# Dividing the last tile's value matmuls and second gate product in an eight-core decoder kernel

### What is the reference?

```python
x = x + attention(layernorm(x))
x = x + cross_attention(layernorm(x), ctx_2048)
# mixture of 8 experts, two are chosen per token; this is the part that the change touches
xf = layernorm(x).reshape(-1, 256)
logits = xf @ router_w.T
topk_vals, topk_idx = jax.lax.top_k(logits, 2)
topk_weights = jax.nn.softmax(topk_vals, axis=-1)
gate = jax.nn.silu(jnp.einsum('nd,edf->enf', xf, w1))      # 8 experts, 128 columns each
value = jnp.einsum('nd,edf->enf', xf, w2)
expert_out = jnp.einsum('enf,efd->end', gate * value, w3)  # 256 columns per expert
out = x + sum over the two chosen experts of weight * expert_out
```

### What does the change do?

In the last tile TensorE makes values 0 before gates 1. Values 1 covers experts 4 and 5 alone; the outputs of experts 0 to 3 are made behind it, and then the values of experts 6 and 7 in bank L1 (`last_value`). VectorE's second product is divided in the same way: `hidden1` has 256 columns instead of 512, `last_hidden` has the other 256. The addition of expert 0 stands ahead of `hidden1`, and `last_hidden` stands behind the addition of expert 3. The outputs of experts 3, 4 and 7 lie in other banks (S1, O, L1 instead of L1, S1, O). On the transfer queue the slots have new numbers and the order is the same.

```diff
-    "hidden1": [191, 233, 272, 293],
+    "hidden1": [191, 233, 272, 294],
...
-    "expert_gate1": [167, 215, 250, 260],
-    "expert_value0": [172, 220, 251, 261],
+    "expert_gate1": [167, 215, 250, 261],
+    "expert_value0": [172, 220, 251, 260],
...
-    "expert_out": [177, 179, 182, 183, 226, 232, 238, 241, 253, 254, 255, 257, 263, 264, 265, 266],
+    "expert_out": [177, 179, 182, 183, 226, 232, 238, 241, 253, 254, 255, 257, 263, 264, 266, 267],
     "add_expert": [
         192, 193, 194, 196, 197, 200, 202, 203, 237, 239, 240, 244, 246, 249, 250, 251,
-        273, 274, 276, 277, 286, 288, 289, 292, 294, 295, 296, 297, 298, 299, 300, 301,
+        273, 274, 276, 277, 286, 288, 289, 292, 293, 295, 296, 297, 299, 300, 301, 302,
     ],
+    "last_value": [265],
+    "last_hidden": [298],
...
             if k == LAST:
-                return (S0, T0b, L0, L1, S1, T1b, L2, O)[e][:, 0:D]
+                return (S0, T0b, L0, S1, O, T1b, L2, L1)[e][:, 0:D]
...
-                for e in range(4):
+                for e in range(2 if (k, i) == (LAST, 1) else 4):
...
+            def last_value():
+
+                pe.wait_ge(added, E * LAST - 2)
+                for e in range(2):
+                    for kc in range(KC):
+                        last = nc.tensor.matmul(L1[:, e * P:(e + 1) * P], w2[:, kc, (E - 2 + e) * P:(E - 1 + e) * P], xnT[:, LAST % 2, kc, :],
+                                                start=kc == 0, stop=kc == KC - 1)
+                last.then_inc(vx_done, 1)
+
             def expert_out(k, pair):
 
-                pe.wait_ge(hh_ready, 2 * k + pair // 2 + 1)
+                pe.wait_ge(hh_ready, 2 * k + (0, 0, 1, 2 if k == LAST else 1)[pair] + 1)
                 if k == LAST:
-                    pe.wait_ge(added, E * k)
-                if pair == (3 if k == LAST else 0):
+                    pe.wait_ge(added, E * k if pair == 3 else E * k - 4)
+                    pe.wait_ge(sg_ready, 2 * k + (2 if pair else 1))
+                if pair == (2 if k == LAST else 0):
                     pe.wait_ge(dl_ready, k + 1)
...
             def hidden(k, i):
-                half = slice(i * HALF, (i + 1) * HALF)
+                columns = HALF // 2 if (k, i) == (LAST, 1) else HALF
+                half = slice(i * HALF, i * HALF + columns)
...
-                nc.vector.tensor_tensor(hh[:, half], sg[:, half], v_bank(k, i)[:], ALU.mult).then_inc(hh_ready, 1)
+                nc.vector.tensor_tensor(hh[:, half], sg[:, half], v_bank(k, i)[:, 0:columns], ALU.mult).then_inc(hh_ready, 1)
+
+            def last_hidden():
+
+                part = slice((E - 2) * P, E * P)
+                dve.wait_ge(vx_done, 2 * TILES + 1)
+                nc.vector.tensor_tensor(hh[:, part], sg[:, part], L1[:, 0:2 * P], ALU.mult).then_inc(hh_ready, 1)
```

More of the change, by code:

```diff
@@ L218 @@
     "load_ones": [0],
-    "store_k": [2, 7, 13, 31],
+    "store_k": [2, 7, 12, 28],
     "load_zeros": [1, 3, 4],
[L221 to L227, removed]
-    "expert_out": [177, 179, 182, 183, 226, 232, 238, 241, 253, 254, 255, 257, 263, 264, 265, 266],
+    "load_k": [5, 10, 16, 34],
+    "store_q": [6, 11, 18, 33],
+    "load_q": [8, 9, 14, 15, 21, 26, 35, 36],
+    "load_m": [13, 17, 20, 25, 31, 37, 38, 44],
+    "store_o": [19, 22, 27, 30, 39, 40],
+    "load_nd": [23, 24, 29, 32, 42, 43],
+    "store_out": [41, 45, 46, 47],
+    "expert_out": [177, 179, 182, 183, 226, 232, 238, 241, 253, 254, 255, 257, 263, 264, 266, 267],
     "add_expert": [
         192, 193, 194, 196, 197, 200, 202, 203, 237, 239, 240, 244, 246, 249, 250, 251,
-        273, 274, 276, 277, 286, 288, 289, 292, 294, 295, 296, 297, 298, 299, 300, 301,
+        273, 274, 276, 277, 286, 288, 289, 292, 293, 295, 296, 297, 299, 300, 301, 302,
     ],
+    "last_value": [265],
+    "last_hidden": [298],
 }
@@ L813, in _ @@
                     expert_value(u, 1)
+                for _ in due(slot, "last_value"):
+                    last_value()
                 for n in due(slot, "expert_out"):
@@ L1833, in _ @@
                     hidden(u, 1)
+                for _ in due(slot, "last_hidden"):
+                    last_hidden()
                 for n in due(slot, "add_expert"):
```

### What did one profiled run look like?

The page is one execution under the profiler, slowest core; times in us unless marked ns, Lnnn a source line. Parts: engine busy times, 40 slices in busy tenths (PEclk is TensorE's granted clock), DMA queues, the critical chain, the costliest instruction groups (busy, mean ns, idle before and its releaser), DMA issues.

```text
span 166.2 us, 3848 instructions; the slowest of 8 cores (163.7 to 166.2 us)
## 1 busy us (share of the span) xinstructions
PE 145.8 (88%) x1372; PEld 106.7 (64%) x1372; DVE 127.2 (77%) x330; ACT 104.9 (63%) x244; POOL 58.4 (35%) x101
## 2 busy tenths in 40 slices
PE   0598987785797999989999999999999999999990
PEld 0384845654465664565555799757688558989980
DVE  4364899999979999989999876899574754376473
ACT  3237889596174868699879487567397864904300
POOL 8200988693565739674502326301010000000000
PEclk9999999999569999999999999999999999999998
DMA  5799999451466337022323137500140001000000
GB/s 83 241 316 306 338 235 186 85 130 41 104 136 119 86 101 194 15 79 76 100 79 95 50 88 162 122 0 4 35 124 8 4 0 36 2 0 0 4 32 32
DMA packets 10657, 15.98 MB, mean 96 GB/s; under 512 B 1886, under 2 KB 8430, under 8 KB 9966
## 3 DMA queue, kind: packets, MB, share of 16 engines
q1 hardware_dynamic: 10350, 15.65, 36.1%
q10 hardware_dynamic: 288, 0.08, 0.2%
HBM read 11.49 MB, written 2.88 MB: 87 GB/s over the span
## 4 chain that ended last, share of the span: by engine, by line
PE 49%; DVE 18%; POOL 11%; DMA 7%; issue 6%; ACT 5%; SPq 3%; POOLq 0%; DVEq 0%; ACTq 0%
PE L L765 7%; PE O L691 7%; DMA vT<-in_ctxT 7%; PE L L739 7%; PE T L677 6%; DVE mx L1563 5%; PE S L651 5%; PE L L751 4%; POOL dd L1145 3%; PE S L739 2%; PE T L751 2%; PE S L539 2%; POOL q_tile L1244 1%; DVE rows L1493 1%; DVE rows L1481 1%
## 5 line engine op out<-in xcount | busy, mean ns | idle before, releaser
L1563 DVE TENSOR_REDUCE mx<-S 128x2 f32<-128x512 f32 x64 | 41.1, 682 | 5.5 <-PE S L651 5.3
L981 ACT ACTIVATE pr<-T 128x512 f32<-128x512 f32 x64 | 35.3, 595 | 5.2 <-PE T L677 4.7
L651 PE MATMUL S<-ks,qs 120*128 120x256 bf16 (+1 forms) x128 | 23.0, 274 | 2.0 <-DVE mx L1563 1.5
L677 PE MATMUL T<-qs,ks 123*128 123x256 bf16 (+1 forms) x128 | 22.6, 274 | 0.2
L651 PEld LDWEIGHTS S<-ks,qs 120*128 120x128 bf16 (+1 forms) x128 | 10.0, 98 | 10.1 <-DVE mx L1563 7.5
L691 PE MATMUL O<-pr,vaug 128*32 128x256 f32 x256 | 15.7, 383 | 0.0
L677 PEld LDWEIGHTS T<-qs,ks 123*128 123x128 bf16 (+1 forms) x128 | 10.6, 97 | 6.6 <-ACT pr L981 2.9
L765 PE MATMUL L<-w,e 128*128 128x256 f32 x54 | 13.6, 381 | 0.2 <-DVE e L1675 0.2
L1687 DVE SCALAR_TENSOR_TENSOR y_out<-L,wt,y_out 128x256 f32<-128x256 f32 x24 | 11.6, 482 | 1.7 <-PE L L765 0.4
L739 PE MATMUL L<-xnT,w 128*128 128x128 f32 x96 | 11.7, 277 | 0.0
L751 PE MATMUL L<-xnT,w 128*128 128x128 f32 x96 | 11.5, 276 | 0.0
(11 more groups left out here) (217 smaller groups left out, 298.6 us busy)
## 6 DMA issues: line engine op xcount, KB each, us to landing
w<-in_w SPq DMA_DIRECT2D x3, 1024.0 KB, 13.8
ks<-k_parts SPq DMA_DIRECT2D x12, 192.0 KB
qs<-q_parts SPq DMA_DIRECT2D x8, 288.0 KB
k_parts<-c_part SPq DMA_DIRECT2D x12, 64.0 KB, 2.1
q_parts<-q_part SPq DMA_DIRECT2D x12, 64.0 KB, 2.0
o_scratch<-o_sb SPq DMA_DIRECT2D x6, 128.0 KB, 1.8
num_den<-o_scratch SPq DMA_DIRECT2D x12, 64.0 KB
ks<-y_out SPq DMA_DIRECT2D x3, 192.0 KB, 5.9
```

Source lines behind the costliest of these rows:

```text
L651: last = nc.tensor.matmul(s_bank[h % 2][:, qc * D:(qc + 1) * D], qs[0:max_row(b % RING), b % RING, HEADS[h], qc * P:(qc + 1) * P], ks[0:ma ...
L677: last = nc.tensor.matmul(t_bank[h % 2][:, lc * D:(lc + 1) * D], ks[0:max_row(b % RING) + PARTS, b % RING, HEADS[h], lc * P:(lc + 1) * P], ...
L981: nc.scalar.activation(pr[:, h // 4, h % 4, :, :].rearrange("p l q -> p (l q)"), t_bank[h % 2][:], ACT.Exp, scale=SCALE_X).then_inc(exp_do ...
L1563: nc.vector.tensor_reduce(mx[:, b, 2 * HEADS[h]:2 * HEADS[h] + 2], s_bank[h % 2][:].rearrange("p (c l) -> p c l", c=2), AX_X, ALU.max).the ...
```

### What were the times without the change?

| | |
|---|---|
| time, median of 3 runs | 168.08 us (167.55 to 168.48) |
| the profiled execution's own time | 167.96 us |
| its span on the slowest core (core 6) | 166.2 us |
| spans of the 8 cores | 163.7 to 166.2 us |
| busy, share of the span | TensorE 88%, VectorE 77%, ScalarE 63%, GpSimd 35% |
| start of the last expert-output matmuls (bank O) | 161.48 us |
| start of the last addition | 163.44 us |
| issue of an output store to its landing | 1.7 us |

### Faster or slower?

Faster: a run takes 0.62% less time than it did.

| | before | after |
|---|---|---|
| median of 22 runs of each | 168.4 us (167.41 to 170.23) | 168.03 us (166.15 to 169.97) |
| ratio after to before, with 95% interval | | 0.9938 (0.9909 to 0.9967) |
| the profiled execution's own time | 167.96 us | 166.15 us |
| its span on the slowest core | 166.2 us (core 6) | 164.4 us (core 2) |
| spans of the 8 cores | 163.7 to 166.2 us | 163.3 to 164.4 us |

The ratio leaves out disturbed runs, which are in the medians; so it says more than the two medians do. By it the kernel after is 0.62% faster (0.33% to 0.91%); of the 168.08 us that the prediction started from, that is 1.0 us (0.55 to 1.5 us).

What follows compares the result with a forecast made beforehand. The prediction took TensorE, then VectorE's fixed-pitch chain of additions, to set the end: 1.15 us earlier start minus 0.4 us for products gives 0.75 us, counted as 0.7, so 167.4 us, range 166.8 to 168.1 us.

Steps and rivals of the forecast that it cites:

- The start of the chain: Last tile's expert additions: chain starts about 1.15 us earlier, from 0.93 us of value matmuls and a 512-column product no longer ahead.
- The products inside the chain: VectorE, last tile: two 256-column products now lie between additions, estimated at 0.2 us each, 0.4 us together.
- TensorE: Last tile: TensorE does not hold the last addition; experts 6 and 7 stall a tenth at most, outputs ahead of additions.
- The first product in time: VectorE, last tile: the first product, now behind values 0 at about 155 us, is done well before.
- The way to a slower kernel: Costlier TensorE-VectorE hand-overs: `last_hidden` late, TensorE idle about 1.5 us before experts 6 and 7; about 168.9 us; slower 0.05.
- The time: Whole kernel: 0.75 us gained, 0.7 counted, 167.4 us; over 0.5% faster 0.39, within 0.5% 0.56, slower 0.05.
- the PSUM surcharge: VectorE's two products inside the addition chain: input from PSUM, taken into the estimate of 0.2 us each.

### Why was the prediction right, and where it missed?

The main cause of the measured outcome: with the values of experts 6 and 7 moved behind the outputs of experts 0 to 3, eight recorded matmuls leave the stretch ahead of the first expert output. It starts 0.90 us earlier, counted from the last tile's first gate matmul (6.33 us instead of 7.23 us), the eight additions that follow one another start 1.12 us earlier, and the last starts 0.85 us earlier (11.36 us instead of 12.21 us). With the values and the second product undivided again and the rest of the change kept, the last addition started at 12.38 or 12.39 us and the kernel was level with the one before, ratio 0.9999 (0.9963 to 1.0034).

- **The start of the chain.** The prediction said that the additions of the last tile form a chain of fixed pitch whose start can be moved, by 0.93 us of value matmuls and by the time for which a 512-column product had held VectorE, about 1.15 us together. Measured: the first output starts 0.90 us earlier and its addition follows it by 0.64 us instead of 0.86 us, 0.90 + 0.22 = 1.12 us. The step was right.
- **The products inside the chain.** The prediction charged 0.2 us for each of the two 256-column products, 0.4 us together. Measured is 0.73 - 0.59 = 0.14 us each, 0.27 us together. This term was mis-sized, although the size stood in the rows: in the kernel before, another operation of 256 columns had put two additions 0.72 us apart instead of 0.59 us. The rest of the 0.2 us was a surcharge for an input from PSUM, a guess; the product with such an input has a recorded length of 0.41 us, like the operation without one. With the measured 1.12 us and 0.27 us the sum is 0.85 us, what the trace shows, and not 0.75 us.
- **TensorE.** The prediction said that TensorE does not hold the chain of additions back. This step missed. It looked for TensorE only at experts 6 and 7, whose outputs were indeed in time. But the eight matmuls moved behind expert 3 come ahead of expert 4's output, which starts at 8.95 us; its addition can't start before about 9.6 us, 0.64 or 0.65 us later. That ties with the additions and products ahead of it, so by luck the sum over VectorE alone came out all the same. With the product of experts 4 and 5 taken out of the chain, into time in which VectorE waited for the first output, addition 3 came 0.14 us earlier (8.73 instead of 8.87 us) and addition 4 and the last one not at all (11.36 us). By a sum over VectorE alone the last one should have come 0.14 us earlier too.
- **The first product in time.** The prediction said that the first product, behind values 0, would be done well before the first output. Measured: it runs from 3.91 to 4.60 us, the output starts at 6.33 us. This is what the swap of gates 1 and values 0 is worth: with the old order of the two and the values still divided, the output waited for the product and the last addition started at 11.57 us, 0.2 us later.
- **The way to a slower kernel** that the prediction named, TensorE idle for 1.5 us before experts 6 and 7, didn't happen: the output matmuls of experts 5 and 6 start 160.09 - 159.66 = 0.43 us apart, the pitch of the others. Only the weight load ahead of expert 6 waited for the last product, for 0.16 us.
- **The time.** Forecast was 0.7 us (0.4%), most likely within 0.5% and with a chance of 0.39 of more. Measured was 0.62% (0.33% to 0.91%), which is 167.0 us of the 168.08 us of before and inside the range of 166.8 to 168.1 us. That is on the far side of the bound of 0.5%, the less likely one by the forecast, but the interval holds both sides. The trace's 0.85 us are 0.51% and lie inside the interval. Two small deductions, the PSUM surcharge of 0.13 us and the rounding down from 0.75 to 0.7 us, put the forecast on the near side of the bound.

What stays open is whether the 0.2 us between the trace's 0.85 us and the 1.0 us of the timed runs is anything but scatter. The start of the last tile's gates moves by 2.4 us between the cores of one execution of the kernel before, and over one execution each of three more kernels that differ only behind it, it ranged from 148.32 to 152.14 us; the interval of 22 runs is 0.3% to either side, or 0.5 us. For two of these kernels, the one with values and product undivided and the one with both gate halves ahead of values 0, the mean span of the eight cores moved against the kernel before by what their tails say, 0.15 us longer for 0.18 us and 0.65 us shorter for 0.64 us. So nothing suggests a gain outside the tail, but no run shows the same means for the changed kernel against the one before.

### What carries over to other kernels?

Where a last stage is a chain of dependent operations at a fixed pitch, its end moves with its start: look for work of the feeding engine that only the chain's later links need, and put it behind the links that can go first. Then write down for each link when its input can be there and when the link before is done, since the moved work reappears ahead of some link in the middle; here one link was tied between both engines, and moving a product out of VectorE's chain alone bought nothing. When whole runs scatter by more than the effect, count from an event just ahead of the change: these tails agreed within 0.02 us on eight cores, while the timed ratios had intervals of 0.3% and more.

### What did the runs show of the hardware?

An operation of VectorE that does not depend on the one before started well before that one's recorded end: 0.40 us behind the start of an addition of 0.48 us (157.24 to 157.64 us), and the addition behind a product of 0.41 us followed after 0.33 us. Additions that depend on each other stood 0.59 us apart. So a product between two dependent additions cost 0.40 + 0.33 - 0.59 = 0.14 us, a third of its recorded length, and one of 512 columns (0.68 us recorded) cost 0.41 us.

The Trainium skill, "Perfetto Trace Analysis", section "DVE / Act Engine Instruction (TENSOR_ADD, Activation, etc)", bears on this: the recorded window of such an instruction goes on until the memory has acknowledged its writes, which is also when its semaphore update is sent, while the next instruction may begin to fetch once the earlier one has finished executing. The trace agrees: the independent operation starts 0.08 us before the recorded end, the dependent one 0.11 us after it.

The hand-over from TensorE to VectorE was the same each time the additions waited for it: the addition started 0.64 or 0.65 us after the start of the two matmul instructions that feed it, for expert 0 and for expert 4 of the changed kernel, and for expert 0 with the values in one piece. The exception, 0.73 us, is expert 0 in the kernel with both gate halves ahead of values 0, in which the first output itself had waited and its two instructions took 0.70 us instead of 0.60 us.
